# A GRU's gate biases: laid into the banks by ScalarE instead of by two matmuls

**Profile.** The page is one execution under the profiler, slowest core; times in us unless marked ns, Lnnn a source line. Parts: engine busy times, 40 slices in busy tenths (PEclk is TensorE's granted clock), DMA queues, the critical chain, the costliest instruction groups (busy, mean ns, idle before and its releaser), DMA issues.

```text
span 502.5 us, 12916 instructions
## 1 busy us (share of the span) xinstructions
PE 416.4 (83%) x5141; PEld 324.9 (65%) x5153; DVE 327.5 (65%) x1040; ACT 223.9 (45%) x523; POOL 140.2 (28%) x173
## 2 busy tenths in 40 slices
PE   4769999999999997799999999975775999889200
PEld 1447787887887783577777777744334999788200
DVE  5545776676798947568898898988883342223154
ACT  3778766666645332455665666431200323322001
POOL 4559100000030001000000000141047777777641
PEclk9999999999999997999999999997657999988755
DMA  6750000000000300000000000001102344431162
GB/s 186 197 168 3 3 4 4 3 3 4 3 5 5 79 10 1 1 1 0 3 1 0 0 0 1 0 2 42 42 12 47 92 99 120 106 94 54 52 167 84
DMA packets 27265, 21.29 MB, mean 42 GB/s; under 512 B 3014, under 2 KB 23628, under 8 KB 27212
## 3 DMA queue, kind: packets, MB, share of 16 engines
q1 hardware_dynamic: 21964, 14.24, 10.0%
q0 software_dynamic: 2560, 5.25, 4.1%
q10 hardware_dynamic: 2688, 1.05, 0.9%
HBM read 13.71 MB, written 6.82 MB: 41 GB/s over the span
## 4 chain that ended last, share of the span: by engine, by line
PE 45%; DVE 20%; POOL 16%; issue 7%; ACT 7%; DMA 3%; SPq 1%; ACTq 0%; DVEq 0%; POOLq 0%
POOL pool_x L456 8%; POOL results L467 8%; PE ps L749 5%; PE ps L750 5%; PE ps L589 4%; PE ps L720 4%; PE ps L517 4%; PE ps L731 3%; PE ps L576 3%; PE ps L519 3%; PE ps L518 3%; PE ps L560 3%; DMA xg<-results 2%; PE ps L787 1%; DVE hot_lo L1273 1%
## 5 line engine op out<-in xcount | busy, mean ns | idle before, releaser
L1575 ACT ACTIVATE hT<-ps 128x640 f32<-128x640 f32 x32 | 22.6, 705 | 76.5 <-PE ps L519 76.2
L456 POOL DMA_INDIRECT pool_x<-x_rows,t_src x40 | 40.2, 1006 | 17.8 <-issue 11.9
L467 POOL DMA_INDIRECT results<-pool_a,t_dst x40 | 39.1, 978 | 12.2 <-issue 12.2
L435 POOL TENSOR_TENSOR wqkv<-wqkv,pool_x 128x256 f32<-128x256 f32 x7 | 5.0, 723 | 132.6 <-DVE wqkv L1133 132.6
L859 PE MATMUL ps<-cpr,hT 128*128 128x128 f32 x280 | 36.0, 293 | 4.8 <-DVE pool_a L1321 4.8
L749 PE MATMUL ps<-w_ih,pool_k 128*128 128x384 f32 x96 | 38.8, 486 | 1.3 <-ACT pool_k L1516 0.7
L750 PE MATMUL ps<-w_hh,pool_a 128*128 128x384 f32 x96 | 38.8, 486 | 0.0
L859 PEld LDWEIGHTS ps<-cpr,hT 128*128 128x128 f32 x280 | 35.0, 208 | 5.6 <-DVE pool_a L1321 5.6
L589 PE MATMUL ps<-wo,ctxT 128*128 128x128 f32 x256 | 32.6, 280 | 0.7 <-DVE ctxT L971 0.7
L498 PE MATMUL ps<-ones_b 128*128 128x512 bf16 x86 | 27.6, 487 | 5.8 <-DMA xg<-in_x 5.8
L517 PE MATMUL ps<-lnT_hi,w_hi 128*128 128x512 f32 x64 | 28.4, 444 | 3.9 <-DVE lnT_lo L933 1.7
(11 more groups left out here) (267 smaller groups left out, 1065.2 us busy)
## 6 DMA issues: line engine op xcount, KB each, us to landing
results<-zeros SPq DMA_DIRECT2D x4, 512.0 KB, 4.6
cfc<-in_L_ffn_c_fc SPq DMA_DIRECT2D x8, 256.0 KB, 2.8
cpr<-in_L_ffn_c_proj SPq DMA_DIRECT2D x8, 256.0 KB, 3.8
wqkv<-in_L_attn_qkv_kernel SPq DMA_DIRECT2D x6, 256.0 KB, 4.1
xg<-in_x SPq DMA_DIRECT2D x16, 64.0 KB, 2.7
x_rows<-pool_v SPq DMA_DIRECT2D x2, 512.0 KB, 3.2
xg<-results SPq DMA_DIRECT2D x4, 256.0 KB, 5.8
ctx_t<-results ACTq DMA_DIRECT2D x4, 256.0 KB, 6.3
```

The costliest lines, as they stand in the source:

```text
L456: pool.indirect_dma_start(xe[:, c, :], None, x2_rows[:, :], bass.IndirectOffsetOnAxis(t_src[:, c:c + 1], 0)).then_inc(ld_xe[e], 16)
L467: pool.indirect_dma_start(results[:, :], bass.IndirectOffsetOnAxis(t_dst[:, c:c + 1], 0), eo[:, r, j, :], None).then_inc(returned[r], 16)
L1575: act.activation(hT[:, r, f, :].rearrange("p (b n) -> p b n", b=2), ps[:, b0:b0 + 2, 0:CAP // 2], ACT.Gelu).then_inc(gelu_done, 1)
```

**Timings so far.**

| | before |
|---|---|
| median time | 504.52 us (504.4 to 506.17) |
| time of the profiled execution | 504.44 us |
| its span | 502.5 us |
| TensorE matmul busy | 416.4 us (83%) |
| VectorE busy | 327.5 us (65%) |
| ScalarE busy | 223.9 us (45%) |
| GpSimd busy | 140.2 us (28%) |

**Reference program.**

```python
for _ in range(NUM_ITERS):                      # 3
    sn = rmsnorm(slots, slot_norm_w)
    scores = jnp.einsum('bkd,bmd->bkm', sn @ Wq.T, k_proj) * SCALE
    attn = jax.nn.softmax(scores, axis=-2)
    attn = attn / (jnp.sum(attn, axis=-1, keepdims=True) + EPS)
    updates = jnp.einsum('bkm,bmd->bkd', attn, v_proj)
    slots = gru_cell(updates, slots, gru_wih, gru_whh, gru_bih, gru_bhh)
# gru_cell
gx = x @ wih.T + bih
gh = h @ whh.T + bhh
r, z = sigmoid(xr + hr), sigmoid(xz + hz)
n = jnp.tanh(xn + r * hn)
return (1.0 - z) * n + z * h
```

**Patch.** The bias matmul of each bank is gone. Once, ahead of the loop, four matmuls put the biases into banks 4 to 7 for blocks 0 and 1, and ACT copies one bank to SBUF (`bias_all`). For every later block ACT writes the 128 x 512 biases into both banks of the block, one instruction of 128 x 1,024 that reads `bias_all` twice. It stands in step n for block n+1, behind the copy of the turned slots and ahead of the squares, and waits until VectorE has read the banks for block n-1. The four gate matmuls add to what stands in the banks.

```diff
+            def seed_banks():
+                for bank in range(4, 8):
+                    last = pe.matmul(ps[:, bank, :], ones_b[:, :], bias[:, :], start=True, stop=True)
+                last.then_inc(bias_full, 1)
+
             def gates(n, b):
                 pe.wait_ge(updT_ready, n + 1)
-                wait(pe, npre_ready, n - 1)
+                if isinstance(n, int) and n < 2:
+                    pe.wait_ge(bias_kept, 1)
+                else:
+                    pe.wait_ge(seeded, n - 1)
                 for t in range(2):
                     bank = ps[:, 4 + 2 * (b % 2) + t, :]
-                    pe.matmul(bank, ones_b[:, :], bias[:, :], start=True, stop=False)
-                    pe.matmul(bank[:, 0:3 * D], updT[:, b % 2, t * P:(t + 1) * P], w_ih[:, :], start=False, stop=False)
+                    pe.matmul(bank[:, 0:3 * D], updT[:, b % 2, t * P:(t + 1) * P], w_ih[:, :], start=False, stop=False,
+                              skip_group_check=True)
                     last = pe.matmul(bank[:, D:4 * D], snh[:, b % 4, 256 + t * P:256 + (t + 1) * P], w_hh[:, :],
-                                     start=False, stop=True)
+                                     start=False, stop=True, skip_group_check=True)
...
             pe.wait_ge(h0_free, 4)
+            seed_banks()
...
+            def seed_gates(n, b):
+                act.wait_ge(npre_ready, n - 1)
+                act.activation(ps[:, 4 + 2 * (b % 2):6 + 2 * (b % 2), :],
+                               bias_all[:, :].unsqueeze(1).to_broadcast([P, 2, 4 * D]), ACT.Copy).then_inc(seeded, 1)
...
                     keep_turned(n + 3, (k + 3) % 8)
+                if 2 <= k + 1 < BLOCKS:
+                    seed_gates(n + 1, (k + 1) % 8)
                 if 0 <= k - 1 < BLOCKS - 8:
                     squares(n - 1, (k - 1) % 8)
...
+            act.wait_ge(bias_full, 1)
+            act.activation(bias_all, ps[:, 4, :], ACT.Copy).then_inc(bias_kept, 1)
```

More of the change, by code:

```diff
@@ L203, in build @@
         sq_out = carve(pool_k, 8 * D)
+        bias_all = carve(pool_k, 4 * D)
         hot_lo = sb("hot_lo", [P, QN, P], BF16)
@@ L238, in build @@
             "x1_ready", "x1T_full", "x1T_free", "h0_full", "h0_free", "x1n_ready"))
+        bias_full, bias_kept, seeded = sem("bias_full"), sem("bias_kept"), sem("seeded")
         (sn_ready, t12_full, snh_ready, sB_full, negmax, exB, vr_ready, u_full, upd_ready, t3_full, updT_ready,
```

**Forecast.** TensorE was taken to bound the loop to about block 19, with ACT and VectorE close behind. The terms -0.3 - 1.7 + 0.6 = -1.4 us gave 503.1 us, range 500.3 to 507.2.

**Outcome.** The edit cost 0.96% of the run time.

| | before | after |
|---|---|---|
| median time | 504.46 us (503.35 to 507.97, 6 runs) | 510.22 us (508.23 to 511.42, 6 runs) |
| profiled execution, its span | 504.44, 502.5 us | 510.55, 508.3 us |
| TensorE matmul busy | 416.4 us | 415.6 us |
| VectorE busy | 327.5 us | 328.0 us |
| ScalarE busy | 223.9 us | 243.1 us |

The ratio of the times, worked out from all runs and not from the two medians, is 1.0096 with a 95% interval of 1.0059 to 1.0132: the kernel became slower, by 3.0 to 6.7 us. ScalarE (ACT) does 19.2 us more; TensorE's busy time hardly moved, partly because a few of the old matmuls' records are missing before, partly because spans of queued matmuls overlap.

The account below looks back on a forecast made before the run.

Parts of the forecast that it names:

- TensorE bounds the loop: Blocks 0 to about 19: TensorE has no idle time, 5.43 us a block; without two bias matmuls, 5.00 us of work.
- The write takes about 1.01 us, 0.90 net: ACT's copy of 1,024 columns in the loop: about 1.01 us, 0.90 net as the next instruction starts 0.11 early.
- the one free wait of ACT (ScalarE), 0.92 us: ACT's wait before the copy of the turned updates, in no chain through itself: 0.92 us, filled by the bias write.
- The loop of ACT: ACT's work per block with the bias write added and its free wait filled: 5.43 - 0.92 + 0.90 = 5.41 us.
- About 0.3 us comes back: 16 blocks in which ACT also computes squares: ACT and VectorE block TensorE's saving, leaving a gain of about 0.3 us.
- 1.7 us from blocks 16 to 19: Blocks without squares and with little other VectorE work: TensorE's 0.43 us a block counts, a gain of 1.7 us in all.
- 0.6 us for the four seed matmuls at the start: Ahead of the loop: four seed matmuls cost 0.85 us of TensorE, of which 0.6 was counted as added time.
- The reserved way to the slower side: Seed costs more or ACT and VectorE push each other: loop 5.6 us in 16 blocks, +2.8 us, kernel at 508.2 us.

**Why the prediction was wrong.**

The forecast was a gain, from 504.5 to 503.1 us, with a range to 507.2; the median came to 510.22, a loss.

**The main cause.** The kernel became slower because the bias write stands ahead of the squares on ACT, and VectorE waits for the squares. The write takes 1.03 us, and the squares behind it start 0.95 us later than they did. In six steps of the loop VectorE starts a Newton iteration for an inverse root from these squares; there it now stood idle for 0.59 us, started 0.67 us late, and the step took 6.1 us instead of 5.45. Six times 0.67 is 4.0 us. With the squares put ahead of the write, in every step or only in those six, the kernel took 505.24 and 505.45 us (505.53 before, in the same session). With them put ahead in all other steps it took 509.91 us. TensorE's side of the change is not the cause: with the bias matmuls put back and ScalarE's writes kept it took 511.13 us. The cure brings back what was lost and no more.

**TensorE bounds the loop, and each block has 0.43 us of bias matmuls.** That was right as far as it goes: TensorE was busy 9.95 us in 10, and the 0.21 us between the gate matmuls of two banks did vanish.

**The write takes about 1.01 us, 0.90 net, and the one free wait of ACT (ScalarE), 0.92 us, takes it up.** The size was right (1.03, 0.95 net, 276.56 to 277.51), and so was the place. The loop of ACT was forecast at 5.41 us; steps without a wait for the squares take 5.34 to 5.51.

**"About 0.3 us comes back" in the 16 blocks with squares.** This is the step that failed. I judged the write by whether ACT itself had room before its next instruction, and not by who waits for the instruction that the write pushes back. The squares were treated as a part of ACT's loop only. Yet in the kernel before VectorE reached the mean square at 273.86 us and the last accumulator read of the squares had started at 273.35: 0.3 us of slack after its 0.20 us, against a push of 0.95. The forecast had no term for this wait, and it measured +4.0 us. With the wait absent (the squares first in the six steps) the 16 steps behind the one that opens the pipeline take 86.62 us together against 86.83 before, 0.2 us less, close to the 0.3 that was forecast: ACT (5.34) and VectorE (5.43 to 5.46 with Newton steps) stand close behind TensorE's 5.43. In that kernel the chain of waits from 249.87 to 266.26 us, three steps long, has only VectorE's work in it.

**1.7 us from blocks 16 to 19.** This term failed too. The steps in question, 5.43, 5.42, 5.39 and 6.03 us before, were 6.11, 5.41, 5.34 and 6.04 after, the first of them one of the six. Even with the squares first they were 5.43, 5.41, 5.34 and 6.03. The loop body is shared by two rounds, so the squares are taken for 18 blocks, not 16 (36 of them in both traces). Newton steps stand in the first two of these four steps. The third, of 5.39 us, still has the last squares and came down only to the 5.34 at which ACT holds the loop; in the fourth, of 6.03, VectorE's statistics have begun. So there were no four light blocks in which TensorE's 0.43 us could count. What the missing matmuls gave in the whole loop is 0.6 us (124.24 against 123.62 us from the first to the last copy of turned slots, with and without them, ACT's writes in both), most of it in the one step that opens the pipeline, 6.25 before and 5.82 after.

**0.6 us for the four seed matmuls at the start.** About right, as far as the traces show it. The last of the matmuls that keep TensorE warm ahead of them ends at 201.35 us and TensorE turns the first slots at 202.06, 0.7 us later; before the change the turn followed at once. But those 20 warming matmuls took 5.08 us in this execution and 5.87 in the one before, so this pair of profiles doesn't show the 0.7 as added time.

**What the prediction didn't have: TensorE's clock.** The profiled execution's span grew by 5.8 us. Of that 1.26 us had built up before the change acts, at the start of the last transposes ahead of the slot attention (194.51 against 193.25 us); in six profiles, of this kernel, the one before and the four variants, that start lies anywhere between 192.81 and 195.66 us. Another 4.40 us came between the first and the last copy of turned slots: 4.0 by the wait, 1.06 in the loop's second step, 4.52 us instead of 3.46, at half clock, less 0.6 won back. The half clock is an addition from one execution; the last section has its rows. The interval of the ratio, 3.0 to 6.7 us, is met by the wait (4.0), the seeds (0.7) and the 0.6 us won back, 4.1 us in all; what lies above that in the median, 1.7 us, isn't settled. The clock is a candidate for it, but only argued.

**The reserved way to the slower side** had ACT and VectorE push each other to 5.6 us in 16 steps. The sum was in the region (it was put at 2.8 us, though 16 times 0.17 is 2.7, against 4.0), but that was luck, as the mechanism was another: ten of those steps did not grow, and six grew by 0.67 us each.

**What to carry to other kernels.**

An instruction that is put into an engine's idle time moves everything between its place and that idle time. So count the slack of each result it pushes back at its consumer on another engine, not the idle time at the end of the gap. The cure cost nothing here (no engine waited for the write in its later place): in an in-order queue, what another engine waits for goes first, and what nobody needs before the next step (the biases here) goes last. And when three engines stand within 2% of each other in a pipelined loop, 5.43, 5.43 and 5.34 us here, relief for one of them is worth almost nothing: 0.6 us here, for 48 matmuls of 0.21 us each.

**What the runs showed of the hardware.**

**The same code, at either clock.** TensorE's granted clock fell again after it had just risen, in some executions and not in others, with the same instructions on TensorE up to there in the changed kernel and its four variants. The windows of TensorE after the change (stretch, length, busy us, clock):

```profile
204.00:206.00 2.00, 0.96 (x7) 1.00 0.00 0
206.00:208.00 2.00, 1.15 (x5) 0.93 0.00 0
208.00:210.00 2.00, 2.00 (x11) 0.50 0.00 0
```

and of the kernel with the squares first in the six steps alone:

```profile
204.00:206.00 2.00, 1.57 (x8) 1.00 0.00 0
206.00:208.00 2.00, 0.15 (x1) 1.00 0.00 0
208.00:210.00 2.00, 2.00 (x15) 1.00 0.00 0
```

Both have the same wait of TensorE, about 1.9 us, ahead of the scores of the second block; in one the clock fell behind it to 0.50, the 1.2 GHz level, in the other it stayed at 1.00, the 2.4 GHz level. The eight weighing matmuls at half clock cost this much in the timelines of TensorE after and before:

```profile
207.90 1.93 PE L733 MATMUL ps<-pool_k 128*128 128x129 f32 x8
```

```profile
206.59 1.05 PE L731 MATMUL ps<-pool_k 128*128 128x129 f32 x8
```

It happened in the profiles of the change and of the kernel with all squares first, where the second step took 4.52 and 4.49 us; the other four profiles have 3.45 or 3.46. The Trainium skill, "TensorE: Matmul & The Clock Gate", section "What's actually happening", describes the same two levels, 1.2 and 2.4 GHz, set by how busy TensorE has recently been, and says of the rise at a kernel's start that its place varies from run to run. The traces agree on the two levels (0.50 and 1.00), and they show the same variation for a fall in the middle of a kernel. It means that about 1 us at this place depends on the execution, and that a profile pair alone would have overstated this change's cost.

**An ACT write across two banks.** 128 x 1,024 from SBUF to PSUM, with the 512 biases read twice, took 1.03 us, and the next instruction started 0.95 us after it. That is the line through the PSUM copies of 256 and 512 columns (0.38 and 0.59 us, so an estimate of 1.01). The read that repeats and the crossing of a bank boundary cost nothing that can be seen.

**Adding to what ScalarE wrote.** The Trainium skill, "PSUM — Partial Sum Buffer", section "The four PSUM rules", says that writes of ScalarE neither set nor clear the bits by which a matmul without the starting flag decides between adding and overwriting, and that it adds where an earlier matmul left the bit set. By that rule the four seed matmuls ahead of the loop, which cover banks 4 to 7 in full, leave them set. The runs agree in so far as the biases are not zero and reach the result of blocks 2 to 23 through ScalarE's writes alone. No run here tried the kernel without the seed matmuls, and the transposes that write the same four banks in full just before them (L702) may have set the bits already; so that the seed matmuls are needed for the bits, and not only for the biases of blocks 0 and 1, isn't shown.
